# The last feed-forward matrix product (w3) by one level of Strassen's algorithm

## The diff under test

The w3 product is cut into 2 x 2 blocks: token halves by feature halves on the left, feature halves by output halves on the right. Seven products, each of 4 token tiles x 16 feature chunks (64 matmuls), replace eight, so a pass has 448 w3 matmuls. Four left-hand sums of activations (128 x 8192 bf16 each) are made by VectorE in each pass, beside the w3 matmuls. The right-hand operands B11, T1, B21, B22, T3, T2, T4 (2 MB each) are made once, in the first pass: in 16 of the h1/h2 groups GpSimd loads a pair of w3 chunks with a cast to bf16 into the tail of activation buffers, VectorE makes four 128 x 512 differences, and SyncE stores all seven chunks into DRAM (`w3t`). Each pass reads `w3t` back. ScalarE copies the four banks of P1 to SBUF, and VectorE adds the later products onto them: the first four outputs after P2, four after P7, four after P4 and four after P3. The x of the second pass is now loaded through three buffers instead of two, and its transposes stand after the 11th to the 18th of the 28 product tiles, through two PSUM banks of their own.

```diff
+W3_ORDER = ("P1", "P2", "P6", "P5", "P7", "P4", "P3")
+W3_BANK = (3, 7, 4, 5, 6, 2)
+OP_B11, OP_T1, OP_B21, OP_B22, OP_T3, OP_T2, OP_T4 = range(7)
...
-    w3b_d = nc.dram_tensor("w3b", [FC, 128, H], BF16, kind="Internal").ap()
+    w3t_d = nc.dram_tensor("w3t", [7, 128, 16, 512], BF16, kind="Internal").ap()
...
+    def w3raw(i):
+        l, r = divmod(i, 8)
+        return ((B0, B1), (A0, A1))[l][r % 2] + 9 * NT
+
+    def w3op(i, which):
+        return el(w3raw(i) + which * 512, 512)
+
+    def w3_acc(kind, c):
+        return el32(T3 + (4 * kind + c) * 1024, 512)
 
...
-        def copy_w3(i):
-            gpsimd.dma_start(out=w3b_d[2 * i:2 * i + 2], in_=w3_d[2 * i:2 * i + 2]).then_inc(d_w3c, 16)
+        def load_w3_pair(i):
+            if i >= 2:
+                gpsimd.wait_ge(d_w3st[i % 2], 16 * (i // 2))
+            gpsimd.dma_start(out=el(w3raw(i), 1024), in_=w3_d[i]).then_inc(d_w3l[i % 2], 16)
+            gpsimd.dma_start(out=el(w3raw(i) + 1024, 1024), in_=w3_d[16 + i]).then_inc(d_w3l[i % 2], 16)
 
...
+            if p == 0:
+                load_w3_pair(0)
...
-                if p == 0 and j < 14:
-                    copy_w3(j + 2)
+                if p == 0 and 1 <= j % 16 <= 8:
+                    load_w3_pair(8 * (j // 16) + j % 16 - 1)
...
+                c0 = 4 * (i % 4)
+                gpsimd.dma_start(out=wslot(W3_RING[i]), in_=w3t_d[OP_T2 if i < 4 else OP_T1, :, c0:c0 + 4, :]
+                                 .rearrange("p c f -> p (c f)")).then_inc(d_w[W3_RING[i]], 16)
+
+            def load_operand(slot, which, done):
+                gpsimd.dma_start(out=el(slot, SLOT), in_=w3t_d[which].rearrange("p c f -> p (c f)")).then_inc(done, 16)
...
+            load_operand(B0, OP_B11, d_b0)
...
+            load_operand(B1, OP_B21, d_b1)
...
+            gpsimd.wait_ge(t_w3p, 28 * p + 4)
+            load_operand(B0, OP_T3, d_b0)
+            gpsimd.wait_ge(t_w3p, 28 * p + 8)
+            load_operand(B1, OP_T4, d_b1)
+            gpsimd.wait_ge(t_w3p, 28 * p + 16)
+            load_operand(T4, OP_B22, d_t4)
...
+                    if p == 0 and 1 <= m <= 8:
+                        i = 8 * layer + m - 1
+                        sync.wait_ge(v_w3t, i + 1)
+                        sync.dma_start(out=w3t_d[:, :, i, :].rearrange("o p f -> p o f"),
+                                       in_=el(w3raw(i), 7 * 512).rearrange("p (o f) -> p o f", o=7)).then_inc(
+                            d_w3st[i % 2], 16)
...
+            sync.wait_ge(a_c11, 32 * (p + 1))
+            for o in range(2):
+                load_acc(o)
+            sync.wait_ge(a_c22, 32 * (p + 1))
+            sync.dma_start(out=af[:, 4 * 512:6 * 512], in_=w3sb_d).then_inc(d_w3s, 16)
+            sync.wait_ge(t_p, prod(p, 31, "P5"))
+                for i in range(3):
+                rr, cc = rows_of_w3(p, o)
+                if o < 8:
+                    sync.dma_start(out=out_d[rr, cc], in_=row(2 + o % 2)).then_inc(d_out[o % 2], 16)
...
+                else:
+                    sync.dma_start(out=out_d[rr, cc], in_=w3_acc(o // 4 - 2, o % 4)).then_inc(d_outx, 16)
+                if o + 2 < 16:
+                    load_acc(o + 2)
+                if p + 1 < NP and o == 3:
+                    for i in range(3, 8):
+                        sync.wait_ge(v_norm, 9 + i - 2)
+                        load_x(p + 1, i)
+        for r in range(2):
+            sync.wait_ge(d_out[r], 16 * NP * 4)
+        sync.wait_ge(d_outx, 16 * NP * 8)
...
+            for q in range(28):
+                g, c = divmod(q, 4)
+                which = W3_ORDER[g]
+                bank = W3_BANK[q % 6]
+                if q in (0, 1, 5):
+                    tensor.wait_ge(v_hh, 64 * (p + 1))
+                elif q < 6:
+                    tensor.wait_ge((v_c22, v_c21, v_c12)[q - 2], 32 * (p + 1))
+                elif q < 10:
+                    tensor.wait_ge(a_w3p1, 4 * p + q - 6 + 1)
+                else:
+                    tensor.wait_ge(v_w3r, 24 * p + q - 10 + 1)
+                if q == 0:
+                    tensor.wait_ge(a_c11, 32 * (p + 1))
+                    tensor.wait_ge(d_b0, 16 * (2 * p + 1))
+                elif q == 4:
+                    tensor.wait_ge(a_c21, 32 * (p + 1))
+                    tensor.wait_ge(d_b1, 16 * (2 * p + 1))
+                elif q == 8:
+                    tensor.wait_ge(v_w3s2, p + 1)
+                elif q == 12:
+                    tensor.wait_ge(v_w3s1, p + 1)
+                elif q == 16:
+                    tensor.wait_ge(v_w3s3, p + 1)
+                    tensor.wait_ge(d_b0, 16 * (2 * p + 2))
+                elif q == 20:
+                    tensor.wait_ge(a_c22, 32 * (p + 1))
+                    tensor.wait_ge(d_b1, 16 * (2 * p + 2))
+                elif q == 24:
+                    tensor.wait_ge(v_w3s4, p + 1)
+                    tensor.wait_ge(d_t4, 16 * (p + 1))
+                left = {"P1": A0, "P2": A1, "P6": A0, "P5": T4, "P7": T2, "P4": A2, "P3": A1}[which]
+                for k in range(16):
+                    if which in ("P6", "P5"):
+                        s = W3_RING[k // 4 + (4 if which == "P5" else 0)]
+                        if c == 0 and k % 4 == 0:
+                            tensor.wait_ge(d_w[s], w3_count(p, s))
+                        right = RING + s * WSLOT + (k % 4) * 512
+                    else:
+                        right = {"P1": B0, "P2": B1, "P7": B0, "P4": B1, "P3": T4}[which] + k * 512
+                    ins = tensor.matmul(bk[bank][:, :], el(left + k * NT + c * 128, 128), el(right, 512),
+                                        start=(k == 0), stop=(k == 15))
+                ins.then_inc(t_w3p, 1)
+                if p + 1 < NP and 10 <= q < 18:
+                    xpose(p + 1, q - 10)
...
+            if p == 0 and m == 9:
+                for r in range(2):
+                    scalar.wait_ge(d_w3st[r], 16 * 4 * (layer + 1))
...
+            for c in range(4):
+                scalar.wait_ge(t_w3p, 28 * p + c + 1)
+                scalar.activation(w3_acc(0, c), bk[W3_BANK[c]][:, :], AF.Copy, bias=0.0, scale=1.0).then_inc(a_w3p1, 1)
...
+        def w3_operands(i):
+            vector.wait_ge(d_w3l[i % 2], 32 * (i // 2 + 1))
+            vector.drain()
+            vector.tensor_tensor(w3op(i, OP_T3), w3op(i, OP_B22), w3op(i, OP_T1), ALU.subtract)
+            vector.drain()
+            vector.tensor_tensor(w3op(i, OP_T1), w3op(i, OP_T1), w3op(i, OP_B11), ALU.subtract)
+            vector.drain()
+            vector.tensor_tensor(w3op(i, OP_T2), w3op(i, OP_B22), w3op(i, OP_T1), ALU.subtract)
+            vector.drain()
+            vector.tensor_tensor(w3op(i, OP_T4), w3op(i, OP_B21), w3op(i, OP_T2), ALU.subtract).then_inc(v_w3t, 1)
+
+        def w3_sums13(p):
+            for b in range(4):
+                vector.wait_ge(d_rl[b], 16 * (2 * p + 2))
+            vector.wait_ge(a_c22, 32 * (p + 1))
+            vector.wait_ge(a_c11, 32 * (p + 1))
+            vector.wait_ge(t_p, prod(p, 31, "P4"))
+            vector.tensor_tensor(tq(T4, 0, 15), tq(T2, 0, 15), tq(A2, 0, 15), ALU.add)
+            vector.drain()
+            vector.tensor_tensor(tq(T2, 0, 15), tq(A0, 0, 15), tq(T2, 0, 15), ALU.subtract)
+            vector.wait_ge(a_c12, 32 * (p + 1))
+            vector.tensor_tensor(tq(T4, 15, 16), tq(T2, 15, 16), tq(A2, 15, 16), ALU.add).then_inc(v_w3s1, 1)
+            vector.drain()
+            vector.tensor_tensor(tq(T2, 15, 16), tq(A0, 15, 16), tq(T2, 15, 16), ALU.subtract).then_inc(v_w3s3, 1)
+
+        def w3_sum2(p):
+            vector.wait_ge(t_w3p, 28 * p + 4)
+            vector.drain()
+            vector.tensor_tensor(tq(A0, 0, 16), tq(T4, 0, 16), tq(A0, 0, 16), ALU.subtract).then_inc(v_w3s2, 1)
+
+        def w3_sum4(p):
+            vector.wait_ge(t_w3p, 28 * p + 8)
+            vector.drain()
+            vector.tensor_tensor(tq(A1, 0, 16), tq(A1, 0, 16), tq(A0, 0, 16), ALU.subtract).then_inc(v_w3s4, 1)
+
+        def w3_bank(p, q):
+            vector.wait_ge(t_w3p, 28 * p + q + 1)
+            return bk[W3_BANK[q % 6]][:, :]
+
+        def w3_scale_add(p, o, dst, half):
+            vector.drain()
+            vector.tensor_tensor(dst, dst, row(4 + half), ALU.mult)
+            vector.wait_ge(d_acc[o % 2], 16 * (8 * p + o // 2 + 1))
+            vector.drain()
+            vector.tensor_tensor(dst, dst, row(o % 2), ALU.add).then_inc(v_w3, 1)
+
+        def w3_temp(p, o):
+            if o >= 2 or p > 0:
+                vector.wait_ge(d_out[o % 2], 16 * (4 * p + o // 2))
+            return row(2 + o % 2)
+
+        def w3_out(p):
+            w3_sums13(p)
+            w3_sum2(p)
+            vector.wait_ge(d_w3s, 16 * (p + 1))
+            vector.wait_ge(a_c21, 32 * (p + 1))
+            for c in range(4):
+                vector.wait_ge(a_w3p1, 4 * p + c + 1)
+                dst = w3_temp(p, c)
+                vector.tensor_tensor(dst, w3_bank(p, 4 + c), w3_acc(0, c), ALU.add).then_inc(v_w3r, 1)
```

(110 more changed lines are left out.)

61 lines of the change are left out of this document (14 added, 47 removed).

## The computation

```python
def _L0_ffn_ref(x, w1_w, w1_s, w2_w, w2_s, h1_w, h1_s, h2_w, h2_s, w3_w, w3_s):
    def _tlin(x, w, s):
        return jnp.einsum('bsi,oi->bso', x, w) * s
    h = jax.nn.silu(_tlin(x, w1_w, w1_s)) * _tlin(x, w2_w, w2_s)
    h = jax.nn.gelu(_tlin(h, h1_w, h1_s), approximate=False)
    h = jax.nn.gelu(_tlin(h, h2_w, h2_s), approximate=False)
    return _tlin(h, w3_w, w3_s)

xn = _layernorm(x, axis=-1)
x = x + _L0_attn_ref(xn, ...) + _L0_ffn_ref(xn, ...)
```

## Where the time went without the edit

| quantity | value |
|---|---|
| time, median of the runs | 2903.65 us |
| the profiled execution: its own time | 2902.71 us |
| its span on the slowest core (core 4) | 2901.2 us |
| spans of the eight cores | 2898.6 to 2901.2 us |
| granted TensorE clock, all cores | 0.999 to 1.0 |
| TensorE (PE) busy | 2870.1 us, 99% of the span |
| VectorE (DVE) busy | 1236.0 us, 43% |
| ScalarE (ACT) busy | 556.5 us, 19% |
| DMA moved | 305.08 MB, mean 105 GB/s |
| the chain that ended last | PE 97%, DMA 1% |
| w3 matmuls (L821), both passes | 1024, 223.1 us busy |
| w3 stage, first pass | from 1353 us to about 1469 us |
| w3 stage, second pass | about 2785 us to the end |

### Profiler output for the unedited kernel

The page is one execution under the profiler, slowest core; times in us unless marked ns, Lnnn a source line. Parts: engine busy times, 40 slices in busy tenths (PEclk is TensorE's granted clock), DMA queues, the critical chain, the costliest instruction groups (busy, mean ns, idle before and its releaser), DMA issues.

```text
span 2901.2 us, 36746 instructions; the slowest of 8 cores (2898.6 to 2901.2 us)
## 1 busy us (share of the span) xinstructions
PE 2870.1 (99%) x13528; PEld 1304.3 (45%) x13528; DVE 1236.0 (43%) x1526; ACT 556.5 (19%) x918; POOL 266.7 (9%) x470
## 2 busy tenths in 40 slices
PE   7999999999999999999999999999999999999999
PEld 3444444444444444444444444444444444444444
DVE  4576332443333633333336772234333336333312
ACT  3444201111111111111124451011111111111100
POOL 1011100011110000001000011000000000000010
PEclk9999999999999999999999999999999999999999
DMA  8564964457776655557645557443555555555552
GB/s 159 80 95 77 141 139 82 68 93 115 114 114 105 118 93 93 93 93 216 137 103 88 88 87 124 127 73 66 92 94 93 93 108 98 95 93 93 93 189 84
DMA packets 108126, 305.08 MB, mean 105 GB/s; under 512 B 11440, under 2 KB 19248, under 8 KB 107696
## 3 DMA queue, kind: packets, MB, share of 16 engines
q0 software_dynamic: 75552, 243.36, 50.3%
q1 hardware_dynamic: 32400, 59.37, 6.7%
HBM read 504.60 MB, written 33.03 MB: 185 GB/s over the span
## 4 chain that ended last, share of the span: by engine, by line
PE 97%; DMA 1%; DVE 0%; DVEq 0%; SPq 0%; issue 0%; POOL 0%; ACT 0%; ACTq 0%; POOLq 0%
PE bk L732 53%; PE bk L668 15%; PE bk L570 8%; PE bk L821 7%; PE bk L719 4%; PE bk L703 4%; PE bk L686 4%; PE bk L614 3%; DMA ab<-x 1%; DMA ab<-w3b 1%; PE bk L549 0%; SPq L455 0%; DVE ab L1221 0%; PE bk L640 0%; PE bk L585 0%
## 5 line engine op out<-in xcount | busy, mean ns | idle before, releaser
L732 PE MATMUL bk<-ab 128*128 128x512 bf16 x7168 | 1548.2, 380 | 2.2 <-DVE af L1277 2.2
L732 PEld LDWEIGHTS bk<-ab 128*128 128x128 bf16 x7168 | 700.3, 98 | 849.4 <-issue 4.2
L668 PE MATMUL bk<-ab 128*128 128x512 bf16 x2048 | 443.7, 379 | 0.0
L1007 ACT ACTIVATE ab<-af,params_s 128x512 bf16<-128x512 f32 x196 | 141.4, 721 | 1062.5 <-DVE af L1277 601.9
L668 PEld LDWEIGHTS bk<-ab 128*128 128x128 bf16 x2048 | 200.0, 98 | 241.7
L570 PE MATMUL bk<-ab 128*128 128x512 bf16 x1024 | 227.1, 383 | 2.3 <-ACT ab L917 1.3
L821 PE MATMUL bk<-ab 128*128 128x512 bf16 x1024 | 223.1, 380 | 1.8 <-ACT ab L917 1.2
L1200 DVE SCALAR_TENSOR_TENSOR ab<-bk,params_s,stg 128x512 bf16<-128x512 f32 x128 | 94.2, 749 | 209.5 <-PE bk L668 183.6
L997 ACT ACTIVATE stg<-bk,params_s 128x512 bf16<-128x512 f32 x128 | 85.4, 683 | 436.0 <-PE bk L668 434.5
L570 PEld LDWEIGHTS bk<-ab 128*128 128x128 bf16 x1024 | 100.5, 98 | 124.3 <-issue 5.9
L821 PEld LDWEIGHTS bk<-ab 128*128 128x128 bf16 x1024 | 99.7, 98 | 122.2 <-issue 3.6
(11 more groups left out here) (89 smaller groups left out, 1650.0 us busy)
## 6 DMA issues: line engine op xcount, KB each, us to landing
ab<-h1T POOLq DMA_DIRECT2D x128, 512.0 KB, 6.4
ab<-h2T POOLq DMA_DIRECT2D x128, 512.0 KB, 6.3
ab<-w12T POOLq DMA_DIRECT2D x64, 512.0 KB, 6.4
ab<-inprojT POOLq DMA_DIRECT2D x32, 512.0 KB, 11.3
ab<-w3b POOLq DMA_DIRECT2D x32, 512.0 KB, 11.1
ab<-x SPq DMA_DIRECT2D x17, 512.0 KB, 8.9
af<-x SPq DMA_DIRECT2D x32, 256.0 KB, 3.8
ab<-convP POOLq DMA_DIRECT2D x16, 512.0 KB, 10.6
```

The source lines that it names most:

```text
L668: ins = tensor.matmul(bk[bank][:, :], pan[:, w, k, :], xn(k, t), start=(k == 0), stop=(k == HC - 1))
L732: ins = tensor.matmul(bk[bank][:, :], wpan(s, 16)[:, k, :], src(k), start=(k == 0), stop=(k == 15))
L1007: scalar.activation(dst, src, AF.Gelu, bias=0.0, scale=params[:, base + mm:base + mm + 1]).then_inc(inc, 1)
```

## Forecast, written ahead of the run

TensorE was taken to bound the kernel at the w3 matmuls: 2903.7 us, less 28 us for removed matmuls, plus 4 us given back, made about 2879 us, range 2873 to 2890 us.

## On the chip

Change in run time: -0.74%.

The changed kernel takes 2885.5 us (median of five executions; 2875.52 to 2886.71 us) against 2903.65 us before (median of three; 2903.31 to 2904.39 us). The ratio of the means is 0.9926, 95% interval 0.9909 to 0.9944, so it is 0.74% faster. Executions in which a whole die ran at a lower clock, which happens with any kernel here, are left out of all that follows.

The account below looks back on a forecast made before the run.

Parts of the forecast that it names:

- Removed, 28 us: In w3 of both passes: 64 matmuls fewer in each, 128 in all at 0.219 us, saving 28 us.
- Operands made in the hidden layers at next to no cost: In 16 hidden-layer groups: four short differences each, at most 4.9 us, while VectorE waits for TensorE; next to nothing on the path.
- The forecast's strongest way to a slower kernel: 16 groups hold VectorE or weight ring 2 us each, w3 waits for operands in both passes: 32 us back, 2908 us.
- The end, 0.7 us: At the kernel's end: a third operation of 0.7 us after the last matmul, where two followed before.
- About 4 us in all given back: Added to the time after the saving: 4 us for work and waits that may reach the path.
- x tiles that three buffers barely feed: Second pass's x, 8.9 us transfers, just feeds one tile per 4 us: 2 to 5 us of TensorE waits in first pass.
- The step that failed: In w3: left-hand sums of about 4.9 us, four to a pass; the first two should run beside P1.
- VectorE keeps up: In w3: a product tile takes about 3.5 us, its VectorE work one to four operations of 0.69 us, x statistics included.

Follow-up runs that it names:

- the repeated change: The changed kernel run once more, unaltered: 2875.68 to 2887.65 us, median 2884.41 us, ratio 0.9914 to the kernel before.

## Review

### Why the prediction was right in size, and wrong in what costs the time

The measured cause of the gain is the 128 matmuls that are gone. On a core without waits the two w3 stages shrank by 15.6 and 13.5 us. With the first product of w3 (P1) computed twice, which puts the 64 matmuls of each pass back and leaves all the rest of the change in, the kernel took 2903.5 us (median), 0.9991 (0.9971 to 1.0012) of the time before. About 10 us of the 28 us are missing in the measured time. The traces put them down to a chain on one core in most executions: activations that are reloaded from DRAM late, VectorE's in-order queue that waits for them, and small transfers that VectorE then needs and that fall behind a 2 MB load of one of w3's new right-hand operands.

The forecast of 2879 us lies between two groups of times, 2875.5 and 2878.7 us without a long core and 2885.5 to 2886.7 us with one. That the range of 2873 to 2890 us held both is owed to its width and not to the reasoning.

- *Removed, 28 us: right.* The 448 matmuls of a pass have 14.1 us less busy time than the 512 had, 28.2 us in two passes.
- *Operands made in the hidden layers at next to no cost: right.* Sixteen times four operations of about 0.43 us stand in VectorE's waiting time; the two hidden layers of the first pass took 781.8 us before and 781.7 us after. The forecast's strongest way to a slower kernel, 2 us in each of 16 groups, did not happen, and neither did w3 start late for its operands: TensorE did not wait for one on any core of the profiled execution, and a 2 MB load landed in 11.0 us (median).
- *The end, 0.7 us: right.* Three operations of 0.69 us follow the last matmul instead of two.
- *About 4 us in all given back, most of it to x tiles that three buffers barely feed: mis-sized, and the wrong transfer.* On core 4 of the profiled execution, which has no w3 waits, VectorE waited 0.2 us for x in the first pass's w3. The loss against the 28 us is 2885.5 - (2903.65 - 28), or about 10 us. The step that failed said that the first two sums run beside P1, and put the reload at nothing: these sums read activations that are stored to DRAM during the layer and read back at its end. Before the change that data was wanted for the second token half only, half a stage later; now it is wanted at once. On the two profiled cores where it let the first sum start only 9.8 and 11.0 us after w3 did, w3 of the first pass took 111.3 and 112.6 us instead of 100.4 us.
- *VectorE keeps up: wrong on a late core.* Its work per tile does fit, but its queue is in order. On the long core of the repeated change the late sums pushed the outputs of P2 (the second of the seven products, the first whose results leave the core) back, so that the second output's store and accumulator load were issued about 1 us after a 2 MB operand load instead of before it. They took 10.7 and 12.0 us, where the pair before the load took 2.4 and 5.3 us; the last output of P2 waited 6.49 us for that store, and the first x tile, which TensorE's own order wants after the 11th product tile, came 9.71 us late. On cores where the sums were up to 8.5 us late, both were issued ahead of the 2 MB load, and w3 took at most 104.2 us. With VectorE not waiting for the reload (its first two sums reading other data, so that the result lacks a part) three executions took 2875.17 to 2876.92 us and no core exceeded 2875.4 us; that agrees with the chain, but by chance three such executions would come about once in 27 times. With only the first x tiles moved ahead, which put the outputs of P2 further back, the time stayed at 2883.8 us: the wait broke up into waits of 2 to 5 us at later places. With only the fourth sum (the one that P3 reads) moved ahead it stayed at 2883.3 us. No run moved the 2 MB load or made the reload earlier, so the chain is read from the traces and its links are not each tested.
- *One core sets the time.* Of the 24 profiled cores of the change and of the fourth sum moved ahead, 22 lose 0 to 4 us in the first pass's w3 and two lose 11 and 12 us, the two whose reload is latest. A forecast from one core's rows has no term for that.

TensorE's clock takes part on the long core. Granted clock and busy times there, from the view of windows (us, PE, PEld, DVE, ACT, POOL busy, then the clock, DMA share, GB/s):

```profile
1391.00:1403.00 12.00, 2.29 (x15) 1.36 (x14) 7.01 (x11) 1.69 (x3) 0.00 (x0) 0.66 0.53 164
1403.00:1409.00 6.00, 6.00 (x30) 2.74 (x29) 4.64 (x9) 2.73 (x6) 0.00 (x0) 0.84 0.46 165
```

In the idle time of 9.71 us the clock fell from 2.4 to 1.2 GHz for a part of these windows, and the product tile after it took 4.72 us instead of 3.62 us. That is 1.1 us, a small part of the 12 us that this core's w3 was longer. The Trainium skill, "TensorE: Matmul & The Clock Gate", Part 1, says that the gate knows only the full and the half rate; the mean values 0.66 and 0.84 are then mixtures, and the trace agrees in that the five matmuls after the first transposes took 631 or 632 ns and all but one of those behind them 378 to 381 ns.

In one execution the reload was ready 16.5 us after its issue on one core (issued at 1336.4 us, the first sum at 1352.9 us) and 24.0 us after it on another (1341.1 and 1365.1 us). Why was not tested. Its neighbours are known: operand loads of 2 MB and 512 KB, the accumulator loads and x are issued in the same 15 us. The late core did not move more than the early one: 279 against 270 GB/s from 1345 to 1400 us, and 232 against 274 GB/s from 1335 to 1355 us, where the reload was issued on both. The Trainium skill, "DMA: Bandwidth & Descriptors", section "Issuing engines are not separate DMA queues", says that transfers issued by different engines share the same 16 DMA engines and interleave. The long waits of SyncE's small transfers behind GpSimd's 2 MB load agree with the sharing; that none of them landed ahead of the large one is more than the section says.

### What to carry to other kernels

Fewer matmuls pay in full where TensorE is the limit and nothing else comes late: on a core without waits 128 fewer gave the 28 us that their busy time promised. But a new order of products also moves the time at which data is first wanted, so ask of every operand, and of old data above all, when it lands and when its first reader now comes, on the slowest core and not on the median one. If moving one late item in an in-order queue only moves the wait elsewhere, look for what made the whole queue late. And expect steps, not slopes: an engine that is 1 us later can have its small transfers fall behind a large one and lose 9 us.

### What the runs showed of the hardware

Transfers around the start of w3 vary much more between cores than compute does. In the 24 profiled cores of the change and of the fourth sum moved ahead, the last part of the same reload landed between 1.9 us before and 10.7 us after the first w3 matmul, while the two hidden layers before it took 781.7 to 782.0 us on all cores of the first profiled execution.

A small transfer that was issued while a 2 MB load was in flight did not land before it. That holds for the 2 MB load in the middle of the first pass's w3 on all 56 profiled cores of the change and its variants: 168 stores and loads of 256 KB were issued by SyncE at least 0.6 us after it and at least 1.5 us before it landed, none landed ahead of it, and they took 9.4 us in the median. The 86 issued in the 4 us before it took 4.1 us in the median. An accumulator load issued 0.01 us after the 2 MB load, on the long core of the run with the early fourth sum, took 12.8 us (from 1379.7 us), where the median of the kernel before is 3.7 us.
